# Splitting most second expert weights inside the first expert tiles, and gate logits with x moving

## The edit

In `gating` only the first four pieces of `W2` (experts 0 and 1) are split as before, all behind the gate's work on x. The other twelve are split in `experts`, two in each of the first six tiles: ACT makes the high part after the first and third gelu, and DVE makes the low part in one instruction instead of TensorE and ACT. As a tile must then not use an expert whose weights are not split yet, every expert gets at least one tile (the count of tokens is taken as one where it is zero), so that tile i uses no expert beyond i. The first nine tiles of TensorE and the first six of ACT and DVE stand outside the loops. The logits are made with the gate's weights (8 columns) stationary and x moving in runs of 256 columns, into 8 partitions; ACT copies them out, and TensorE turns them back into token order (`back`). GpSimd subtracts once for four tiles. The last raw expert lies in the buffer for early weights of the next stage, whose loads wait for the twelve pieces.

```diff
@@ -736,8 +736,10 @@
         raw_last1 = view(work, 4 * HKP + 2 * D + 2 * C * P, [Q1])
-        raw_last2 = view(work, 0, [2, Q2])
-        W2_EARLY, W2_MORE, W2_LATE = 5, 9, 13
+        raw_last2 = wkv1_early[:, 1:KV_EARLY].rearrange("p i c s n -> p i (c s n)")
+        W2_BEFORE = 4
+        AHEAD = W2_BEFORE // 2
+        logits_T = view(work, 0, [2, 4 * P])[0:E]
         GT = 4
@@ -875,6 +880,7 @@
         def w2_hi(act, q):
             w2_loaded(act, q)
+            wait(act, s_wlv, q - 1 - W2_BEFORE)
             nc.scalar.activation(piece_b16[:, q, 0, :], w2_raw(q), ACT.Copy, scale=WS).then_inc(s_whi, 1)
         def w2_difference(pe, q):
@@ -888,6 +894,11 @@
+        def w2_lo_by_vector(dve, q):
+            dve.wait_ge(s_whi, q + 1)
+            nc.vector.scalar_tensor_tensor(out=piece_b16[:, q, 1, :], in0=w2_raw(q), scalar=WS, in1=piece_b16[:, q, 0, :],
+                                           op0=ALU.mult, op1=ALU.subtract).then_inc(s_wlv, 1)
+
         def w2_lo(act, q):
@@ -920,7 +931,7 @@
                     for g in range(NG):
-                        sp.wait_ge(s_xl, GT * (g + 1))
+                        sp.wait_ge(s_xl, g + 1)
                         sp.wait_ge(s_xh, g + 1)
@@ -959,9 +970,8 @@
                     def x_lo(g):
...
                         wait(pool, s_st[g % 2], 16 * (g // 2))
-                        for j in range(GT):
-                            nc.gpsimd.tensor_tensor(xs_g[:, g % 2, j, 1, :], xn_g[:, g % 2, j], xs_g[:, g % 2, j, 0, :],
-                                                    ALU.subtract).then_inc(s_xl, 1)
+                        nc.gpsimd.tensor_tensor(xs_g[:, g % 2, :, 1, :], xn_g[:, g % 2], xs_g[:, g % 2, :, 0, :],
+                                                ALU.subtract).then_inc(s_xl, 1)
                     reciprocal_roots(0)
@@ -972,6 +982,11 @@
                 def _(act):
...
                     nc.scalar.copy(b1_cols[:].rearrange("p e f -> p (e f)"), pB1).then_inc(s_b1, 1)
+
+                    def logits_copy(g, par):
+
+                        act.wait_ge(s_lt, g + 1)
+                        nc.scalar.copy(logits_T[:, par], banks[0:E, 3 + par, :]).then_inc(s_lc, 1)
                     def step(g, par, h):
@@ -979,22 +994,20 @@
                             act.wait_ge(s_tx, 2 * g + (pair + 1))
-                            wait(act, s_lg, g - 1)
+                            wait(act, s_lt, g - 1)
                             nc.scalar.copy(xT_g[:, par, pair], pGX[:, pair]).then_inc(s_tc, 1)
+                        if g > 0:
+                            logits_copy(g - 1, 1 - par)
                     for g in range(NG):
                         step(g, g % 2, g // 2)
-                        q = g - NG + W2_EARLY
-                        if q >= 0:
-                            w2_hi(act, q)
-                        if q >= 1:
-                            w2_lo(act, q - 1)
-                    for q in range(W2_EARLY, N2):
+                    logits_copy(NG - 1, 1)
+                    w2_hi(act, 0)
+                    for q in range(1, W2_BEFORE):
                         w2_hi(act, q)
                         w2_lo(act, q - 1)
-                        if q == W2_MORE + 1:
-                            act.wait_ge(s_se, 1)
-                            nc.scalar.activation(top_v[:, 3, :], top_v[:, 3, :], ACT.Exp).then_inc(s_ex, 1)
-                    w2_lo(act, N2 - 1)
+                    act.wait_ge(s_se, 1)
+                    nc.scalar.activation(top_v[:, 3, :], top_v[:, 3, :], ACT.Exp).then_inc(s_ex, 1)
+                    w2_lo(act, W2_BEFORE - 1)
                 @block.tensor
                 def _(pe):
@@ -1010,35 +1023,44 @@
                             last.then_inc(s_tx, 1)
-                        if not isinstance(g, int) or g > 0:
+                        if g > 1:
+                            back(g - 2, par)
+                        if g > 0:
                             product(g - 1, 1 - par)
                     def product(g, par):
...
                             pe.wait_ge(s_tc, 2 * g + (pair + 1))
-                            for j in range(2):
-                                at = bass.ds(g * (GT * E) + (2 * pair + j) * E, E)
-                                for c in range(C):
-                                    last = nc.tensor.matmul(banks[:, 2, at], xT_g[:, par, pair, c, j * P:(j + 1) * P],
-                                                            wg[:, c, :], start=(c == 0), stop=(c == C - 1))
+                            for c in range(C):
+                                last = nc.tensor.matmul(banks[0:E, 3 + par, pair * 2 * P:(pair + 1) * 2 * P], wg[:, c, :],
+                                                        xT_g[:, par, pair, c, :], start=(c == 0), stop=(c == C - 1))
+                        last.then_inc(s_lt, 1)
+
+                    def back(g, par):
+
+                        pe.wait_ge(s_lc, g + 1)
+                        for j in range(GT):
+
+                            at = g * GT * E + j * E
+                            last = nc.tensor.matmul(banks[:, 2, at:at + E], logits_T[:, par, j * P:(j + 1) * P],
+                                                    ident[0:E, 0:E], start=True, stop=True)
                         last.then_inc(s_lg, 1)
...
                         step(g, g % 2, g // 2)
-                        if g > NG - W2_EARLY:
-                            w2_difference(pe, g - NG + W2_EARLY - 1)
                     product(NG - 1, 1)
-                    for q in range(W2_EARLY - 1, W2_MORE):
-                        w2_difference(pe, q)
+                    back(NG - 2, 0)
+                    back(NG - 1, 1)
+                    w2_difference(pe, 0)
...
                     nc.tensor.matmul(banks[:, 4, 0:NCOL], ones16, sel, start=True, stop=True).then_inc(s_pf, 1)
-                    for q in range(W2_MORE, W2_LATE):
-                        w2_difference(pe, q)
+                    w2_difference(pe, 1)
+                    w2_difference(pe, 2)
                     def hot(g, par):
@@ -1050,8 +1072,7 @@
                         hot(g, g % 2)
-                        if W2_LATE + g < N2:
-                            w2_difference(pe, W2_LATE + g)
+                    w2_difference(pe, W2_BEFORE - 1)
                 @block.vector
                 def _(dve):
@@ -1066,7 +1087,7 @@
                     def group_xn(g):
-                        wait(dve, s_xl, GT * (g - 1))
+                        wait(dve, s_xl, g - 1)
                         wait(dve, s_tx, 2 * (g - 1))
@@ -1116,7 +1137,7 @@
                         link(nc.vector.tensor_tensor_scan(incl[:, e, :], ones_t, pTot[:, :, e], 0.0, ALU.mult, ALU.add))
-                    link(nc.vector.tensor_scalar(tiles_i[:, 0, :], incl[:, :, T - 1], float(TT - 1), None, ALU.add))
+                    link(nc.vector.tensor_scalar(tiles_i[:, 0, :], incl[:, :, T - 1], 1.0, float(TT - 1), ALU.max, ALU.add))
                     link(nc.vector.tensor_scalar(tiles_i[:, 1, :], tiles_i[:, 0, :], TT.bit_length() - 1, None, ALU.arith_shift_right))
@@ -1196,10 +1217,13 @@
+                    for i in range(E - AHEAD):
+                        write(i)
+                    sp.wait_ge(s_wlv, N2 - W2_BEFORE)
                     for i in range(KV_EARLY):
-                        write(i)
+                        write(E - AHEAD + i)
                         wkv1_load(sp, i)
-                    with sp.Fori(KV_EARLY, NT) as i:
+                    with sp.Fori(E - AHEAD + KV_EARLY, NT) as i:
                         write(i)
                 @block.gpsimd
@@ -1250,6 +1274,10 @@
                             wait(pe, s_ye, i)
+                            if isinstance(i, int) and i < AHEAD:
+                                pe.wait_ge(s_wlo, 4 * (i + 1))
+                            elif isinstance(i, int) and i < E:
+                                pe.wait_ge(s_wlv, 2 * (i + 1) - W2_BEFORE)
                         for s in range(2):
@@ -1282,8 +1310,10 @@
                     transposes(0)
-                    tile(0)
-                    with pe.Fori(0, (NT - 1) // 2) as i:
+                    e = tile(0)
+                    for i in range(1, E + 1):
+                        e = tile(i, i - 1, e)
+                    with pe.Fori(E // 2, (NT - 1) // 2) as i:
                         e = tile(2 * i + 1, 2 * i, expert(2 * i))
@@ -1304,8 +1334,11 @@
                                                      scale=1.0 / WS).then_inc(s_ge, 1)
-                    tile(0)
-                    with act.Fori(1, NT) as i:
+                            if isinstance(i, int) and i < E - AHEAD and b % 2 == 0:
+                                w2_hi(act, 2 * (i + AHEAD) + b // 2)
+                    for i in range(E - AHEAD):
+                        tile(i)
+                    with act.Fori(E - AHEAD, NT) as i:
                         tile(i)
                 @block.vector
@@ -1333,12 +1366,17 @@
                     def tile(i, before=None):
```

(13 more changed lines are left out.)

## The computation

```python
def _L0_ffn_ref(x, Wg, bg, W1, b1, W2, b2):        # x: layer norm of (4, 512, 256)
    gate_logits = jnp.einsum('bsd,de->bse', x, Wg) + bg            # 8 experts
    gate_probs = jax.nn.softmax(gate_logits, axis=-1)
    topk_probs, topk_idx = jax.lax.top_k(gate_probs, 2)
    topk_probs = topk_probs / jnp.sum(topk_probs, axis=-1, keepdims=True)
    onehot = jax.nn.one_hot(topk_idx, 8, dtype=x.dtype)
    weights = jnp.einsum('bske,bsk->bse', onehot, topk_probs)
    h = jnp.einsum('bsd,edf->bsef', x, W1) + b1                    # W1: (8, 256, 1024)
    h = jax.nn.gelu(h, approximate=False)
    y = jnp.einsum('bsef,efd->bsed', h, W2) + b2                   # W2: (8, 1024, 256)
    return jnp.einsum('bsed,bse->bsd', y, weights)
```

## Where the time went without the edit

| what | value |
|---|---|
| median of three runs | 1280.63 us (1279.92 to 1281.22) |
| profiled execution, its own time | 1280.01 us |
| profiled execution, its span | 1278.3 us |
| busy PE, PE weight loads, DVE, ACT, POOL | 92%, 73%, 70%, 52%, 43% |
| mean granted clock of TensorE, share of full speed | 0.956 |
| first instruction of `gating` and of `experts` in the span | 262.1 us and 361.8 us |

### One profiled run, no edit

How to read it: one execution, slowest core, us unless ns; L and a number is a source line. 1 busy time by engine, 2 the same in 40 slices (tenths; PEclk the granted TensorE clock), 3 DMA queues, 4 the chain that set the end, 5 groups by cost and what they waited for, 6 DMA issues and landing times. The chain is left out here.

```text
span 1278.3 us, 29658 instructions
## 1 busy us (share of the span) xinstructions
PE 1175.0 (92%) x9028; PEld 937.9 (73%) x9029; DVE 899.9 (70%) x1845; ACT 665.7 (52%) x1807; POOL 546.0 (43%) x665
## 2 busy tenths in 40 slices
PE   6699999969879999999999999996999999977897
PEld 4478888867358898888888898784677777754443
DVE  4799999873445555555555555265899999977997
ACT  2499999836522333323333232343666666645785
POOL 4677777663021111111111211135899999730100
PEclk9799999968879999999999999997999999989999
DMA  5250000063213111111111121312111111000101
GB/s 170 83 159 25 1 1 1 1 205 118 75 58 95 49 45 49 49 49 49 49 41 49 49 49 41 103 35 55 31 34 34 34 34 36 13 1 1 34 33 66
DMA packets 51180, 67.36 MB, mean 53 GB/s; under 512 B 6708, under 2 KB 41648, under 8 KB 50993
## 3 DMA queue, kind: packets, MB, share of 16 engines
q1 hardware_dynamic: 44209, 47.69, 11.6%
q0 software_dynamic: 6912, 18.88, 5.5%
HBM read 47.95 MB, written 18.61 MB: 52 GB/s over the span
## 5 line engine op out<-in xcount | busy, mean ns | idle before, releaser
L1304 ACT ACTIVATE work<-banks,b_cols 128x256 f32<-128x256 f32 x312 | 131.0, 471 | 300.0 <-PE banks L1242 300.0
L573 ACT ACTIVATE work<-banks,nmax 128x77 f32<-128x77 f32 x1024 | 228.9, 388 | 0.5 <-issue 0.2
L1242 PE MATMUL banks<-work,region_a 128*128 128x256 f16 x1872 | 225.7, 274 | 0.9 <-DVE work L1315 0.9
L692 PE MATMUL banks<-region_b,work 128*128 128x256 f16 x1920 | 223.1, 275 | 3.3 <-DVE x_res L512 3.3
L1257 PE MATMUL banks<-region_b,work 128*128 x1872 | 223.3, 273 | 0.0
L692 PEld LDWEIGHTS banks<-region_b,work 128*128 128x128 f16 x1920 | 189.3, 99 | 26.5 <-DVE work L500 2.9
L1242 PEld LDWEIGHTS banks<-work,region_a 128*128 x1872 | 183.8, 98 | 24.0 <-issue 1.2
L1257 PEld LDWEIGHTS banks<-region_b,work 128*128 128x128 f16 x1872 | 181.5, 98 | 20.3
L1322 DVE CAST work<-work 128x512 f16<-128x512 f32 x156 | 66.3, 425 | 151.6 <-ACT work L1304 151.6
L626 POOL TENSOR_TENSOR work<-work,srec 128x1232 f32<-128x1232 f32 x64 | 143.8, 2246 | 40.5 <-DVE srec L546 40.5
L1208 POOL COPY idx_ring<-slot_token 128x2 int32 (+1 forms) x41 | 7.5, 183 | 357.1 <-PE banks L1231 307.8
(11 more groups left out here) (224 smaller groups left out, 1743.1 us busy)
## 6 DMA issues: line engine op xcount, KB each, us to landing
ys<-work SPq DMA_DIRECT2D x39, 256.0 KB, 2.1
region_a<-in_L_ffn_W SPq DMA_DIRECT2D x31, 256.0 KB, 2.9
region_b<-in_L_ffn_W SPq DMA_DIRECT2D x7, 1024.0 KB, 7.6
x_res<-in_x SPq DMA_DIRECT2D x4, 1024.0 KB, 11.1
xs<-region_b SPq DMA_DIRECT2D x8, 512.0 KB, 3.4
out<-x_res SPq DMA_DIRECT2D x8, 512.0 KB, 2.9
wkv_early<-in_L_xattn_w_kv SPq DMA_DIRECT2D x6, 256.0 KB, 3.4
work<-xs,idx_ring POOLq DMA_INDIRECT x80, 2.8
```

Of the source, the lines that this page charges most:

```text
L573: nc.scalar.activation(S[:, par, h * SK:(h + 1) * SK], pS[:, b, at:at + SK], ACT.Exp, bias=nmax[:, par, h:h + 1], scale=softmax_scale).the ...
L692: last = nc.tensor.matmul(pO, PT[:, par, pp, j, :], VW[:, pv, b2, j, :], start=(n == 0), stop=(n == 3 * J - 1))
L1242: last = nc.tensor.matmul(banks[:, b, (f % 2) * TT:(f % 2) * TT + TT], wA[:, bass.ds(e, 1), o:o + P].rearrange("p a m -> p (a m)"), xgT[:, ...
L1304: nc.scalar.activation(hf[:, b % 2, k * TT:(k + 1) * TT], banks[:, b, k * TT:(k + 1) * TT], ACT.Gelu, bias=b1f[:, bass.ds(e * FC + (2 * b ...
```

## Timing with the edit

The kernel now needs 1.5% less time.

The changed kernel took 1262.35 us (median of four runs, 1261.27 to 1263.1), the kernel before 1280.93 us beside it: a ratio of 0.9847, with a 95% interval of 0.9833 to 0.9862. The ratio is an estimate over the runs, not the quotient of the medians, which is 0.9855. By the medians it is 18.6 us less.

The account below looks back on a forecast made before the run. The prediction took gating to have no engine as limit throughout and the expert tiles to be bound by TensorE, busy throughout. Its terms, 12 + 4 + 5 - 3 - 1 = 17 us, gave 1263 us, range 1253 to 1272 us.

Parts of the forecast that it names:

- The wait behind the selection of the experts: In gating, ahead of the prefix scans: DVE's 12.50 us idle behind queued weight pieces goes, a gain of 12 us.
- The one-hots: In gating's rounds of one-hots: DVE's waits of about 1.84 us for TensorE go, a gain of 4 us or so.
- The groups of the gate: In gating before the logits: four groups no longer carry pieces, a gain of only 5 us of 9.60 us idle.
- The new product's price: In the gate's groups: about 4 us for 1,024 fp32 columns at the low clock, against 3.42 us for the old product.
- What was given back: At the end of gating: the fourth piece behind the one-hots costs 2 to 4 us, entered in the sum as 3.
- The tiles: In six expert tiles: two DVE instructions of about 1.2 us each, mostly in DVE's idle half; 1 us lost in all.
- the way to the other side: TensorE's clock stays low through gating, and DVE's and ACT's additions delay six tiles (27 us): near 1306 us; slower had 0.04.

## Afterwards

### Why the prediction was right, and where a step of it missed

**The main cause.** Twelve of the sixteen pieces of the second expert weights (128 x 1024 each, split into fp16 parts) left the gating block for the first six expert tiles, and with them went waits of VectorE behind TensorE's queue. Of the 18.6 us gained (1280.93 to 1262.35), 18.5 us are gating's (99.69 to 81.15 us). With the pieces moved and the gate left as it was, the kernel took 1265.34 us (the kernel before 1282.48 us beside it) and gating 83.55 us, so 16.1 us come from moving the pieces. Changing only the order in which TensorE takes the pieces gave 1281.31 us, no gain beside the same 1282.48: the wait ahead of the prefix scans fell by 9.3 us and the one-hots grew by 9.3 us.

**The wait behind the selection of the experts.** Forecast 12 us, because the two prefix products, with which each expert's tokens are counted, stood behind pieces whose weights were still on their way. The stage lost 11.85 us (18.52 to 6.67). Right, in size and reason.

**The one-hots**, masks from which the slot table is made in eight rounds. Forecast 4 us or so from rounds in which VectorE waited 1.84 us for TensorE, which had a piece in between. Measured 5.5 us (19.72 to 14.23): three rounds had waited so.

**The groups of the gate**, eight groups of tokens that are normalized, transposed and multiplied with the gate's weights. Forecast 5 us, all put down to the four pieces that these groups carried, with TensorE at its low clock and a new product no cheaper than the old. The size came out (5.2 us), but by luck, as the pieces alone gave less than half of it; this is the step that missed. With the pieces gone but the old product, the groups gained only 2.3 us: TensorE, busy with transposes and products of 8 columns, stayed at a granted clock of 0.50 and took 5.01 us a group. With the new product the clock rose from 0.50 to 1.00 at 280.0 us, during the first product with x moving (277.9 to 280.8 us), and the transposes of a group, 1.97 us at 276.0 us, took 1.10 us at 280.7 us: the full level came 20 us earlier in the block than before. With the new logits alone, all pieces left in gating, it rose during that first product too. But this run gained nothing (the groups took 53.26 us, 52.80 before), because the turn of the logits back into token order and the pieces made a group 6.02 us long at full clock. So the last 3 us need both.

GpSimd's merged subtraction was taken out together with the new product in the run with the old gate, so its share was not measured. The traces speak against a gain from it: with the new logits alone GpSimd still subtracted four times a group, and the clock rose all the same. And the eighth group's statistics on VectorE began 31.5 us after the first group's in the changed kernel, but 27.9 to 28.4 us after it in the kernel before and in every run with four subtractions.

The new product's price was put at about 4 us at the low clock, from a matmul of 512 columns. The first one took 2.94 us, but the clock rose in its last 0.8 us; its eight recorded matmuls started 0.43 us apart before that, which would make 3.4 us at the low clock (an estimate). At the full clock it took 1.90 us. The old product took 3.42 us at 0.50 and 1.85 us at 1.00. So "no cheaper" held at either clock, and what the new product gave lay in the clock.

**What was given back.** The last piece behind the one-hots was to cost 2 to 4 us, summed as 3. It cost 4.0 us, the upper end: from the slot table to the tiles 0.85 us became 4.89. With that piece's products moved ahead of the one-hots, it was 0.53 us and the kernel took 1257.73 us (the kernel before 1282.48 us beside it). TensorE's granted clock was 0.50 from 328 us on, through the one-hots and this piece, so that the fp32 product of each half of the piece took 1.91 to 1.95 us, where it takes 1.02 us at the full clock.

**The tiles.** 1 us was allowed for the pieces in the first six tiles. VectorE's two instructions a tile took 1.22 us each, near the 1.2 us forecast, but from first to last output the tiles took 412.9 us and 412.8 before, since TensorE was busy throughout and VectorE had the idle time. The start of the tiles was even 1.1 us shorter: their first 36 products took 5.60 us instead of 6.46. So the way to the other side, in which VectorE and ScalarE delay every one of these tiles, did not come about.

For gating alone the terms made 12 + 4 + 5 - 3 = 18 us, and 18.5 were measured: the one-hots gave 1.5 us more and the last piece took 1 us more. With the allowance for the tiles, which was not needed, 17 us were forecast in all, and the median moved by 18.6: 1263 us forecast, 1262.35 measured.

### What to carry to other kernels

Work that a later stage needs can be done where the engine that sets the pace is another one: here twelve pieces cost 16 us in a block of small dependent steps, and nothing that could be seen on VectorE and ScalarE beside a TensorE that is busy throughout. When a wait is a queue behind work that is itself waiting for a transfer, ask first what the order alone would do: where the same work must still pass before the block ends, the wait may only move, as 9.3 us did here. And look at what stands last in a block before all engines meet: one piece, moved ahead by a line, was worth 4 us.

### What the runs showed of the hardware

The products of the one-hots did not care for the clock. Costliest group of that stage, first in the changed kernel, with the granted clock at 0.50 from 328 us on, then in the kernel before, with the clock at 1.00 until 356 us (line, operation, shapes, count, then busy us, mean ns of one, idle before):

```profile
L1069 PE MATMUL banks<-work 128*128 128x82 f16 x64 | 11.3, 333 | 4.6 <-DVE work L1172 4.5
```

```profile
L1047 PE MATMUL banks<-work 128*128 128x82 f16 x64 | 11.0, 331 | 1.2 <-DVE work L1151 1.2
```

That is 333 and 331 ns; at one level alone, 47 of them from 331 to 340 us in the changed kernel took 333 ns and 31 from 342 to 354 us in the kernel before 329 ns. So TensorE's low clock in the one-hots, for which the prediction's way to a slower kernel had 2 us, cost nothing that can be seen there; it did cost time in the long fp32 products of the last piece behind them.

GpSimd's merged subtraction showed a lock between two engines. A group of the gate in the changed kernel's timeline, in which the rise of the clock falls too:

```profile
275.98 1.97 PE L1023 MATMUL banks<-ident,region_b 128*128 128x128 f32 x8 [2.55 <-DVE region_b L1096]
277.08 2.13 POOL L973 TENSOR_TENSOR region_b<-region_b 128x1024 f16<-128x1024 f32 x1 [1.11 <-ACT region_b L994]
...
277.69 1.54 DVE L1087 TENSOR_SCALAR work<-work 128x4 f32<-128x4 f32 x1
...
277.88 2.94 PE L1036 MATMUL banks<-region_b,work 128*8 128x256 f32 x8
...
278.69 0.14 PEld L1036 LDWEIGHTS banks<-region_b,work 128*8 128x8 f32 x1 [0.29 <-issue]
279.12 0.14 PEld L1036 LDWEIGHTS banks<-region_b,work 128*8 128x8 f32 x1 [0.29 <-issue]
...
280.74 1.10 PE L1023 MATMUL banks<-ident,region_b 128*128 128x128 f32 x8
...
282.27 0.17 DVE L1087 TENSOR_SCALAR work<-work 128x4 f32<-128x4 f32 x1
...
282.75 1.90 PE L1036 MATMUL banks<-region_b,work 128*8 128x256 f32 x8
```

DVE's addition on 4 elements of each partition took 1.54 us, where it takes 0.17 us five us later, and ended at 279.23 us; GpSimd's subtraction, begun before it, ended at 277.08 + 2.13 = 279.21 us. The Trainium skill, "SBUF — State Buffer", section "SBUF: two separate sides", calls the pair of ports that the two engines share an exclusive lock: of a GpSimd instruction and a VectorE instruction in a mode with two ports or with two inputs from SBUF, the one that starts first holds it for the whole instruction. The trace agrees, to 0.02 us.

The clock's rise stands in the same rows and in this window (start and end, length, busy us of PE, PEld, DVE, ACT, POOL, granted clock, DMA share, GB/s):

```profile
275.00:280.00 5.00, 4.02 (x14) 2.25 (x15) 4.93 (x15) 2.22 (x3) 3.78 (x3) 0.50 0.91 289
```

Up to 280 us the clock was 0.50, from 280 to 290 us 1.00. The transposes of two groups, 1.97 us and then 1.10 us, lie on either side. The product of 2.94 us was still running at the rise, and its weight loads came 0.43 us apart (278.69 and 279.12) before it; the next product took 1.90 us.
